# Attention kernel: each head's maxima turned alone by a 128-column stationary tile, with the order of the front and of the loop dealt anew

## The chip, the cores and the metric

The kernel runs on one core of a Trainium2 chip. The core has five engines that run side by side and wait for each other through semaphores: TensorE (PE, with its weight loads PEld), VectorE (DVE), ScalarE (ACT), GpSimd (POOL) and SyncE (SP), which issues DMAs. The metric is the device time of one execution in microseconds.

## What is computed

A layer norm with a rectifier, then masked attention over a graph of 512 nodes with 8 heads of 16 dimensions, then a projection and a residual:

```python
h = jnp.maximum(_layernorm(x, axis=-1), 0.0)
msg = h_neigh[None, :, :] + E[edge_types]          # edge_types is adj
q = (h_target @ Wq.T + bq).reshape(Bt, H, DH)      # h_target is h
k = (msg @ Wk.T + bk).reshape(Bt, Bn, H, DH)
v = (msg @ Wv.T + bv).reshape(Bt, Bn, H, DH)
scores = jnp.einsum('bhd,bnhd->bhn', q, k) / np.sqrt(DH)
scores = jnp.where(mask, -1e9, scores)             # mask: adjacency == 0
attn = softmax(scores); attn = jnp.where(mask, 0.0, attn)
out = jnp.einsum('bhn,bnhd->bhd', attn, v).reshape(Bt, d)
return x + out @ Wo.T + bo
```

Only edges that are there count, so the message of an edge is always that of type 1, and k and v need to be computed once per neighbour. x is 512 x 128, in float32.

## The kernel before, in words

There is no loop in the program: Python loops write out each engine's instructions in a fixed order, and the engines meet through semaphores. What an engine has in its queue behind a waiting instruction waits too.

**Front.** x, the packed weights and the adjacency (once by target, once by neighbour) are loaded. VectorE takes statistics of x (L426, L430), makes the normalised x (L437), TensorE transposes it (L561) with an identity that GpSimd wrote (L220 to L226), and ScalarE rectifies it. q and k are projected in float32, and each is cut into three bf16 parts (`split`): an engine writes a part, TensorE subtracts it from the float32 value in PSUM with the matrix `minus16` (`take_k_away` L569, `take_q_away` L577), the next part is taken from what is left (`take_k_part` L339, `take_q_part` L347 on ScalarE for the first half of q, L453 to L458 on VectorE for the second; k's last part is VectorE's, L471). GpSimd copies parts to further slots (L249), and SP copies them per head into `stack` (L212): 96 rows (`PAIR_ROWS`) that hold pairs of parts, so that one bf16 matmul of 96 rows gives a score at nearly float32 precision. Two more rows (`MAX_ROWS`) are for the maxima: ones on the k side (SP, L198 and L202), the negative maximum in two bf16 pieces on the q side. Heads 4 and 5, and heads 6 and 7, share a turn, and their second one uses four rows, whose first two are switched off by a tile `second` (L227 to L229).

**Loop.** For each head h and each tile t of 128 targets, TensorE computes scores by target (`score_by_target`, L621, called A here with its number 4h+t; head 0 is L609), and VectorE finds the masked maximum of each row (`find_max`, L483) over 512 neighbours. When all four tiles of a head are there, GpSimd splits the maxima in two bf16 pieces (`split_max`, L261 and L263), TensorE turns them from columns into rows (`turn_max`, L631: four matmuls per turn, stationary `max_parts`, moving `minus16`), and ScalarE places them in `stack` (`place_max`, L371). Then TensorE computes the scores again, by neighbour (`score_by_neighbour`, L655, N here, in the order of `ORDER`, place 0 to 31), this time with the maximum taken away by the extra rows; ScalarE takes the exponential into `prob` (L400). Edges that are not there are removed in one of three ways: TensorE adds a veto to the bank first (`ON_PE`, L650), VectorE subtracts the veto from the scores before the exponential (`ON_DVE`, `mask_scores`, L498), or GpSimd multiplies the probability by zero after it (`ON_POOL`, `cut`, L269). Three PSUM banks serve A, three serve N: A waits for the maximum three before it, N for the exponential or mask three before it.

**End.** `prob` is multiplied with V (16 dimensions, ones for the sum, 32 columns per head) for heads 0 to 3 in the loop (`first_product_with_v`, L672) and for heads 4 to 7 in two pieces of targets at the end (`last_product_with_v`, L682; piece 0 is three target tiles, piece 1 the last). A row of tiny values (the guard's row, `tiny_row`, `add_tiny` L550) opens each sum so that it is never zero. VectorE normalises (L518 to L522), transposes back (L531), TensorE projects (L700) and adds the residual (L692), which GpSimd prepared (`add_out_bias`, L274).

`A_BEFORE`, `TURN_AT`, `PLACED_AT`, `FIRST_AT` are tables of numbers: how many A stand ahead of each N, at which place and after how many A a turn or a product is issued, after which exponential ScalarE places a head's maxima.

## Time and profile before

| what | us |
|---|---|
| median of 2 runs (50.44 to 50.51) | 50.47 |
| the profiled execution | 50.51 |
| its span, first to last instruction | 48.8 |
| PE busy | 43.0 (88%) |
| DVE busy | 38.7 (79%) |
| ACT busy | 33.4 (68%) |
| POOL busy | 30.3 (62%) |

Busy time alone says little here, because the stretches have different limits. The chain of work that ended last is followed back from the last instruction, at each step to what released it; the timeline shows instructions of each engine in order of time, merged where they are alike. A matmul's row shows its latency; in a stream the next one starts long before it ends, so starts are compared.

### The profile page before, as it was taken

What the parts mean: (1) busy time and instruction counts of PE and PEld (TensorE: products, weight loads), DVE (VectorE), ACT (ScalarE), POOL (GpSimd) and SP (SyncE); (2) the same over time, 40 slices, a digit from 0 to 9 for tenths busy, and PEclk for the clock granted to TensorE, in tenths of its full rate; (3) what the DMA queues carried; (4) which work ended last, traced back from release to release, by engine and by line L of the source; (5) the groups of instructions that cost most, each with busy time, mean ns of one, the idle gap of its engine ahead of it and who ended that gap; (6) DMA issues with size and microseconds to landing.
All of it is one profiled execution on the core that took longest, in us unless ns stands there. A gap on an engine that the chain in (4) does not pass through costs nothing.

```text
span 48.8 us, 813 instructions
## 1 busy us (share of the span) xinstructions
PE 43.0 (88%) x245; PEld 17.1 (35%) x247; DVE 38.7 (79%) x111; ACT 33.4 (68%) x59; POOL 30.3 (62%) x51
## 2 busy tenths in 40 slices
PE   0799779989997999999999999999999999997800
PEld 0333325734416343334344143313221223275500
DVE  2103779897999999999999969997949999879400
ACT  0190657769993399898999818997999998300420
POOL 5889105099982989893999399927999980000000
PEclk9999999999999999999999999999999999999999
DMA  0679997990099999800000000000000000000032
GB/s 0 44 262 445 406 360 204 370 392 7 20 217 190 188 297 200 176 8 0 0 13 0 0 0 0 7 0 0 0 0 0 0 0 7 0 13 0 0 125 90
DMA packets 2081, 4.93 MB, mean 101 GB/s; under 512 B 264, under 2 KB 796, under 8 KB 1820
## 3 DMA queue, kind: packets, MB, share of 16 engines
q1 hardware_dynamic: 1500, 2.38, 21.0%
q10 hardware_dynamic: 576, 2.49, 13.3%
q8 instruction: 2, 0.03, 0.3%
q14 instruction: 3, 0.02, 0.1%
HBM read 3.02 MB, written 0.26 MB: 67 GB/s over the span
## 4 chain that ended last, share of the span: by engine, by line
PE 62%; DMA 13%; DVE 12%; ACT 4%; issue 3%; SPq 0%; DVEq 0%
PE ps L655 16%; PE ps L621 15%; PE ps L672 8%; DMA xt<-x_dram 8%; PE ps L682 7%; DMA stack<-split 6%; PE ps L650 4%; PE ps L631 4%; PE ps L561 2%; DVE ctxT L531 2%; DVE stats L426 2%; DVE turned_U L518 2%; DVE split L471 2%; PE ps L592 1%; DVE scaled L522 1%
## 5 line engine op out<-in xcount | busy, mean ns | idle before, releaser
L483 DVE CUSTOM_DVE_ANT_0 masked_scores<-ps,mask_b 128x512 bf16<-128x512 f32 x32 | 20.0, 686 | 0.9 <-PE ps L609 0.5
L269 POOL TENSOR_TENSOR prob<-prob,live 128x512 int32<-128x512 int32 x11 | 13.7, 1273 | 0.0
L400 ACT ACTIVATE prob<-ps 128x512 f32<-128x512 f32 x22 | 11.7, 597 | 0.9 <-PE ps L655 0.8
L655 PE MATMUL ps<-stack 98*128 98x512 bf16 (+1 forms) x32 | 10.8, 381 | 0.1
L621 PE MATMUL ps<-stack 96*128 96x512 bf16 x28 | 10.1, 381 | 0.4 <-DMA stack<-split 0.4
L498 DVE TENSOR_TENSOR masked_n<-ps,veto 128x512 f32<-128x512 f32 x10 | 6.4, 688 | 1.0 <-PE ps L655 0.9
L371 ACT ACTIVATE stack<-ps 2x512 bf16<-2x512 f32 (+1 forms) x8 | 4.6, 589 | 2.8 <-PE ps L631 2.7
L400 ACT ACTIVATE prob<-masked_n 128x512 f32<-128x512 f32 x10 | 5.9, 627 | 0.3
L655 PEld LDWEIGHTS ps<-stack 98*128 98x128 bf16 (+1 forms) x32 | 3.0, 97 | 5.5 <-DVE masked_n L498 1.5
L546 PE MATMUL ps<-ones 128*128 128x512 bf16 x9 | 3.4, 554 | 1.5 <-DVE ones L419 1.5
L621 PEld LDWEIGHTS ps<-stack 96*128 96x128 bf16 x28 | 2.6, 96 | 5.6 <-issue 1.9
L249 POOL COPY split<-split 128x512 int32<-128x512 int32 (+1 forms) x4 | 1.9, 512 | 4.2 <-ACT split L339 2.4
L682 PE MATMUL ps<-prob,V 128*32 128x384 f32 (+1 forms) x64 | 4.3, 385 | 0.0
L672 PE MATMUL ps<-prob,V 128*32 128x512 f32 x32 | 4.3, 604 | 0.0
L255 POOL TENSOR_SCALAR live<-adj_n_sb 128x512 int32<-128x512 int32 x2 | 3.9, 1931 | 0.0
L261 POOL CAST max_parts<-row_max 128x4 bf16<-128x4 f32 (+1 forms) x6 | 1.3, 209 | 4.0 <-DVE row_max L483 3.9
L609 PE MATMUL ps<-k_head,q 128*128 128x512 f32 x8 | 3.6, 592 | 0.0
L408 ACT ACTIVATE y<-ps 128x384 f32<-128x384 f32 (+1 forms) x2 | 0.8, 384 | 3.9 <-PE ps L700 3.9
L650 PE MATMUL ps<-veto,minus 128*128 128x512 bf16 x9 | 3.4, 381 | 0.0
L327 ACT ACT_TABLE_LOAD x1 | 1.3, 1283 | 2.2 <-issue 2.2
L483 DVE DVE_READ_ACCUMULATOR2_ANT row_max<- 128x1 f32 x32 | 2.6, 83 | 0.0
L682 PEld LDWEIGHTS ps<-prob,V 128*32 128x32 f32 x64 | 1.6, 109 | 2.2 <-issue 1.2
(75 smaller groups left out, 55.3 us busy)
## 6 DMA issues: line engine op xcount, KB each, us to landing
stack<-split SPq DMA_DIRECT2D x8, 192.0 KB, 3.9
adj_b_sb<-adj_b_dram ACTq DMA_DIRECT2D x1, 1024.0 KB, 7.1
adj_n_sb<-adj_n_dram ACTq DMA_DIRECT2D x1, 1024.0 KB, 10.4
pk<-pack_k_dram ACTq DMA_DIRECT2D x1, 322.0 KB, 4.0
xt<-x_dram SPq DMA_DIRECT2D x1, 256.0 KB, 3.8
pw<-pack_w_dram SPq DMA_DIRECT2D x1, 192.0 KB, 5.0
out_dram<-y SPq DMA_DIRECT2D x1, 192.0 KB, 1.9
brow<-bias_rows_dram SPq DMA_DIRECT2D x1, 128.0 KB, 8.3
```

The lines of the kernel that those rows point to most:

```text
L255: nc.gpsimd.tensor_scalar(live[:, LIVE_TILES.index(t), :], adj_n_sb[:, t * B:(t + 1) * B], 0.0, 0.0, ALU.is_equal, ALU.is_equal).then_inc( ...
L269: nc.gpsimd.tensor_tensor(bits, bits, live[:, LIVE_TILES.index(t), :], ALU.mult).then_inc(cut_done, 1)
L371: nc.scalar.activation(stack[PAIR_ROWS:rows_of(h), h, SIDE["q"], :], ps[PAIR_ROWS:rows_of(h), MAX_BANK, :], ACT.Copy).then_inc(max_placed, 1)
L400: nc.scalar.activation(prob[:, h, t, :], scores, ACT.Exp, scale=DH ** -0.5).then_inc(exp_done, 1)
L483: nc.vector.tensor_tensor_reduce(out=masked_scores[:, k % len(A_BANKS), :], in0=ps[:, A_BANKS[k % len(A_BANKS)], :], in1=mask_b[:, t, :], ...
L498: nc.vector.tensor_tensor(masked_n[:, ON_DVE.index((h, t)), :], ps[:, B_BANKS[k % len(B_BANKS)], :], veto[:, t, :], ALU.subtract).then_inc ...
L609: nc.tensor.matmul(ps[:, bank, :], q32[:, t * P:(t + 1) * P], k_head_0[:, :], start=True, stop=True).then_inc(scores_b, 1)
L621: nc.tensor.matmul(ps[:, A_BANKS[k % len(A_BANKS)], :], stack[0:PAIR_ROWS, h, SIDE["q"], t * P:(t + 1) * P], stack[0:PAIR_ROWS, h, SIDE["k ...
L650: nc.tensor.matmul(bank, minus16[:, :], veto[:, t, :], start=True, stop=False)
L655: nc.tensor.matmul(bank, stack[0:rows_of(h), h, SIDE["k"], t * P:(t + 1) * P], stack[0:rows_of(h), h, SIDE["q"], :], start=(h, t) not in O ...
L672: last = nc.tensor.matmul(ps[j * CT:(j + 1) * CT, ACC_BANK, :], V[:, t, j, :], prob[:, j, t, :], start=False, stop=t == V_FIRST[-1], tile_ ...
L682: last = nc.tensor.matmul(ps[j * CT:(j + 1) * CT, TAIL_ACC[i], 0:tiles * P], V[:, t, HG + j, :], prob[:, HG + j, t, first * P:(first + til ...
```

## The change

- GpSimd writes the guard's row right after `eps`; `second` goes, and with it one of SP's DMAs; the two others become one over all heads.
- Every head is turned alone (8 turns instead of 6). The stationary tile of a turn is 128 columns wide: `max_parts` gets a row of 128 columns for each turn and target tile, of which two hold the maxima and the others zeros. VectorE zeroes it once, right after `ones`.
- k's last part is taken by ScalarE, between q's second and third; `mask_b(1)` moves behind q's parts on VectorE; `take_q_away(0, (0,))` goes ahead of `project_v((0, 1))`; `copy_v` goes ahead of `place_max(0)`.
- GpSimd's queue is dealt anew, with the residual's bias last. VectorE masks nine tiles instead of ten, TensorE vetoes twelve instead of eleven; one of VectorE's masks (place 18) stands between its maxima 27 and 28.
- The order of the loop, of the products with V and of the end is new: all last products now stand behind the last N.

```diff
-ON_POOL = [(0, 1), (1, 3), (0, 3), (2, 1), (1, 1), (3, 1), (3, 3), (2, 3), (4, 3), (5, 1), (4, 1)]
-ON_DVE = ORDER[22:32]
+ON_POOL = [(0, 1), (1, 1), (1, 3), (0, 3), (3, 3), (2, 3), (3, 1), (2, 1), (5, 1), (4, 1), (4, 3)]
+ON_DVE = [ORDER[18]] + [ORDER[24]] + [ORDER[23]] + ORDER[25:29] + ORDER[30:32]
-A_BEFORE = (9, 10, 10, 13, 14, 14, 17, 17, 18, 19, 21, 22, 23, 23, 24, 28, 29, 30, 30, 30)
-TURNS = ((0,), (1,), (2,), (3,), (4, 5), (6, 7))
-TURN_AT = ((0, 7), (3, 11), (6, 15), (10, 20), (15, 26), (23, 32))
-PLACED_AT = {1: 2, 2: 5, 3: 9, 4: 14, 5: 16, 6: 21, 7: 21}
-V_FIRST, V_LAST = (0, 2, 1, 3), ((0, 1, 2, 3), (0, 1, 3, 2))
-FIRST_AT = ((15, 25), (20, 32), (24, 32), (27, 32))
+A_BEFORE = (9, 9, 10, 12, 13, 14, 16, 17, 17, 19, 20, 20, 21, 23, 23, 25, 26, 27, 27, 28, 29, 31)
+TURNS = ((0,), (1,), (2,), (3,), (4,), (5,), (6,), (7,))
+TURN_AT = ((0, 7), (3, 11), (6, 15), (10, 19), (14, 23), (18, 27), (22, 32), (25, 32))
+PLACED_AT = {1: 2, 2: 5, 3: 9, 4: 13, 5: 17, 6: 20, 7: 22}
+V_FIRST, V_LAST = (2, 0, 3, 1), ((0, 1, 2, 3), (3, 0, 2, 1))
+FIRST_AT = ((20, 28), (22, 32), (25, 32), (29, 32))
...
-        max_parts = sb("max_parts", [P, H, MAX_ROWS, BT], bf16)
+        max_parts = sb("max_parts", [P, len(TURNS), BT, P], bf16)
...
             nc.gpsimd.memset(eps[:, :], EPS).then_inc(eps_set, 1)
+            nc.gpsimd.memset(tiny_row[:, :], 0.0).then_inc(tiny_zero, 1)
...
+            pool.wait_ge(tiny_zero, 1)
+            nc.gpsimd.memset(tiny_row[:, DH:P:CT], TINY).then_inc(tiny_set, 1)
...
-            nc.gpsimd.memset(second[:, :], 1.0).then_inc(second_ones, 1)
-            pool.wait_ge(second_ones, 1)
-            nc.gpsimd.affine_select(out=second[:, :], in_=second[:, :], compare_op=ALU.is_ge, fill=0.0, base=-MAX_ROWS,
...
+                end = PAIR_ROWS + MAX_ROWS * len(TURNS[turn])
+                high, low = (max_parts[:, turn, :, PAIR_ROWS + row:end:MAX_ROWS].rearrange("p t h -> p h t")
+                             for row in range(MAX_ROWS))
...
-            add_out_bias()
+            make_live(1)
             split_max(0)
             make_live(3)
             split_max(1)
-            make_live(1)
+            add_v_bias()
             split_max(2)
-            add_v_bias()
+            pool.wait_ge(live_ready, 1)
+            cut(0, 1)
             split_max(3)
+            cut(1, 1)
+            split_max(4)
             pool.wait_ge(live_ready, 2)
...
             take_k_part(1)
             take_q_part(1)
+            take_k_part(2)
             take_q_part(2)
...
             make_even_vetoes()
+            copy_v()
             place_max(0)
-            copy_v()
...
             nc.vector.memset(ones[:, :], 1.0).then_inc(ones_set, 1)
+            nc.vector.memset(max_parts[:, :, :, :], 0.0).then_inc(max_parts_zero, 1)
...
-            dve.wait_ge(k_part_taken, 2)
-            nc.vector.tensor_scalar(split[:, HOME["k"][2], SIDE["k"], :], ps[:, K_BANK, :], bk_col, None, ALU.add).then_inc(
-                k_part_ready, 1)
             take_q_part(2)
+            make_mask_b(1)
...
                 for t in range(BT):
-                    turned = nc.tensor.matmul(ps[rows, MAX_BANK, t * P:(t + 1) * P],
-                                              max_parts[:, first:last + 1, :, t].rearrange("p h r -> p (h r)"), minus16[:, :],
-                                              start=True, stop=True)
+                    last = nc.tensor.matmul(ps[:, MAX_BANK, t * P:(t + 1) * P], max_parts[:, turn, t, :], minus16[:, :],
+                                            start=True, stop=True)
...
-            score_places(0, 28)
+            score_places(0, 26)
             pe.wait_ge(max_found, H * BT)
             for i in range(len(PIECES)):
                 add_tiny(TAIL_ACC[i], PIECES[i][1] * P)
-            score_places(29, 29)
+            score_places(27, 31)
             last_product_with_v(0, 0)
-            score_places(30, 30)
-            last_product_with_v(1, 0)
-            score_places(31, 31)
             last_product_with_v(0, 1)
             last_product_with_v(0, 2)
             last_product_with_v(0, 3)
...
```

In TensorE's new order the turns stand between these matmuls (v is a veto, T a turn, F a first product): ... T3 A19 v N10 N11 A20 v N12 A21 A22 N13 T4 v N14 A23 A24 N15 A25 v N16 A26 N17 T5 N18 A27 N19 F2 A28 v N20 A29 A30 N21 A31 T6 F0 v N22 N23 N24 T7 F3 N25 N26, two guard rows, N27 N28 F1 v N29 N30 N31, and then the last products.

## Rows read from the trace of the kernel before

**Rows 1.** Chain that ended last, front: start us, us, what.

```profile
0.80 3.78 DMA xt<-x_dram
...
4.60 0.88 DVE stats L426 x4
...
10.71 0.75 DVE split L471
11.46 0.40 DVE split L458
```

**Rows 2.** Timeline of VectorE, front: start us, us, engine, line, operation, tiles, count [idle].

```profile
0.97 0.48 DVE L419 MEMSET ones<- 128x512 bf16 x1 [0.97 <-PEq L781]
3.88 0.17 DVE L422 TENSOR_REDUCE is_head<-head_rows 128x1 f32<-128x16 f32 x1 [2.43 <-POOL head_rows L234]
```

**Rows 3.** Instructions grouped by line and shape: last, busy us, mean ns | idle.

```profile
L522 DVE TENSOR_TENSOR scaled<-turned_U,recip 128x256 f32<-128x256 f32 x1 | 0.4, 425 | 0.0
...
L522 DVE TENSOR_TENSOR scaled<-turned_U,recip 128x64 f32<-128x64 f32 x1 | 0.2, 225 | 0.0
L220 POOL MEMSET ident<- 128x128 bf16 x1 | 0.2, 205 | 0.0
...
L221 POOL MEMSET ident<- 128x128 f32 x1 | 0.2, 201 | 0.0
```

**Rows 4.** Timeline of ScalarE, two parts of k and q.

```profile
9.54 0.69 ACT L339 ACTIVATE split<-ps,pk 128x512 bf16<-128x512 f32 x1
10.11 0.48 ACT L347 ACTIVATE split<-ps,pk 128x256 bf16<-128x256 f32 x1
```

**Rows 5.** Timeline of TensorE's matmuls, around turn 3 and the first product with V.

```profile
23.33 0.38 PE L621 MATMUL ps<-stack 96*128 96x512 bf16 x1
...
23.76 0.38 PE L621 MATMUL ps<-stack 96*128 96x512 bf16 x1
24.07 0.38 PE L631 MATMUL ps<-minus,max_parts 128*2 128x128 bf16 x4
24.39 0.39 PE L621 MATMUL ps<-stack 96*128 96x512 bf16 x1
...
27.02 0.38 PE L621 MATMUL ps<-stack 96*128 96x512 bf16 x1
27.33 1.07 PE L672 MATMUL ps<-prob,V 128*32 128x512 f32 x8
28.32 0.39 PE L621 MATMUL ps<-stack 96*128 96x512 bf16 x1
```

**Rows 6.** Weight loads of 128 and of 2 columns, grouped by line and shape.

```profile
L655 PEld LDWEIGHTS ps<-stack 98*128 98x128 bf16 x24 | 2.3, 97 | 3.8 <-issue 0.8 <-DVE masked_n L498 0.6 <-ACT prob L400 0.5
...
L631 PEld LDWEIGHTS ps<-minus,max_parts 128*2 128x2 bf16 x16 | 0.8, 82 | 1.7 <-POOL max_parts L263 1.3 <-issue 0.4
```

**Rows 7.** Timeline of VectorE (and last ScalarE) in loop and end.

```profile
22.19 0.69 DVE L483 CUSTOM_DVE_ANT_0 masked_scores<-ps,mask_b 128x512 bf16<-128x512 f32 x1
...
22.80 0.69 DVE L483 CUSTOM_DVE_ANT_0 masked_scores<-ps,mask_b 128x512 bf16<-128x512 f32 x1
...
33.06 0.76 DVE L492 TENSOR_SCALAR veto<-adj_n_sb 128x512 bf16<-128x512 int32 x2
...
35.74 6.17 ACT L400 ACTIVATE prob<-masked_n 128x512 f32<-128x512 f32 x10
...
35.99 5.25 DVE L498 TENSOR_TENSOR masked_n<-ps,veto 128x512 f32<-128x512 f32 x8 [0.63 <-PE ps L655]
```

**Rows 8.** Timeline of GpSimd: end of a split, and the last cuts.

```profile
23.21 0.20 POOL L263 TENSOR_TENSOR max_parts<-row_max,max_parts 128x4 bf16<-128x4 f32 x1
...
33.84 6.22 POOL L269 TENSOR_TENSOR prob<-prob,live 128x512 int32<-128x512 int32 x5
```

**Rows 9.** Chain that ended last, the last products with V.

```profile
40.52 1.43 PE ps L682 x16
...
41.96 0.90 PE ps L682 x8
```

More of the change, by code:

```diff
@@ L130, in gnn_kernel @@
         ones = sb("ones", [P, 512], bf16)
-        second = sb("second", [2 * MAX_ROWS, B], bf16)
         q32 = sb("q32", [P, B])
@@ L196, in _ @@
             sp.wait_ge(ones_set, 1)
-            for heads, count in ((slice(0, ALONE), ALONE), (PAIRED_FIRST, PAIRS)):
-                sp.dma_start(stack[PAIR_ROWS:PAIR_ROWS + MAX_ROWS, heads, SIDE["k"], :],
-                             ones[0:MAX_ROWS, :].rearrange("p (h n) -> p h n", h=1).to_broadcast([MAX_ROWS, count, N])
-                             ).then_inc(ones_loaded, 16)
-            sp.wait_ge(second_set, 1)
-            sp.dma_start(stack[PAIR_ROWS:PAIR_ROWS + 2 * MAX_ROWS, PAIRED_SECOND, SIDE["k"], :],
-                         second[:, :].rearrange("p (h n) -> p h n", h=1).to_broadcast([2 * MAX_ROWS, PAIRS, N])
+            sp.dma_start(stack[PAIR_ROWS:PAIR_ROWS + MAX_ROWS, :, SIDE["k"], :],
+                         ones[0:MAX_ROWS, :].rearrange("p (h n) -> p h n", h=1).to_broadcast([MAX_ROWS, H, N])
                          ).then_inc(ones_loaded, 16)
@@ L237, in _ @@
             nc.gpsimd.memset(veto_bias[:, :], VETO).then_inc(veto_bias_set, 1)
-            nc.gpsimd.memset(tiny_row[:, :], 0.0).then_inc(tiny_zero, 1)
-            pool.wait_ge(tiny_zero, 1)
-            nc.gpsimd.memset(tiny_row[:, DH:P:CT], TINY).then_inc(tiny_set, 1)
             def copy_slots(name, n, ready):
@@ L504, in _ @@
                     make_mask_b(2)
-            for k in range(4, 32):
-                find_max(k // BT, k % BT)
-            make_odd_veto(3)
-            make_odd_veto(1)
-            dve.wait_ge(veto_even_ready, 1)
-            dve.wait_ge(veto_odd_ready, 2)
-            for tile in ORDER[22:32]:
-                mask_scores(*tile)
             def normalise(step, bank, g, first, tiles):
@@ L533, in turn_back @@
                                         "p k c -> p (k c)")).then_inc(ctx_ready, 1)
+            for k in range(4, 28):
+                find_max(k // BT, k % BT)
+            dve.wait_ge(veto_even_ready, 1)
+            mask_scores(*ORDER[18])
+            for k in range(28, 32):
+                find_max(k // BT, k % BT)
+            make_odd_veto(1)
+            make_odd_veto(3)
+            dve.wait_ge(veto_odd_ready, 2)
+            mask_scores(*ORDER[24])
+            mask_scores(*ORDER[23])
+            mask_scores(*ORDER[25])
+            mask_scores(*ORDER[26])
+            mask_scores(*ORDER[27])
+            mask_scores(*ORDER[28])
+            mask_scores(*ORDER[30])
+            mask_scores(*ORDER[31])
             normalise(0, ACC_BANK, 0, 0, BT)
-            for i in range(len(PIECES)):
-                normalise(1 + i, TAIL_ACC[i], 1, *PIECES[i])
-                turn_back(i)
+            normalise(1, TAIL_ACC[0], 1, *PIECES[0])
+            turn_back(0)
+            normalise(2, TAIL_ACC[1], 1, *PIECES[1])
+            turn_back(1)
         @block.tensor
@@ L624, in turn_max @@
             def turn_max(turn):
-                first, last = TURNS[turn][0], TURNS[turn][-1]
-                rows = slice(PAIR_ROWS, PAIR_ROWS + MAX_ROWS * len(TURNS[turn]))
                 pe.wait_ge(max_split, turn + 1)
                 if turn >= 1:
-                    pe.wait_ge(max_placed, first)
+                    pe.wait_ge(max_placed, TURNS[turn][0])
                 for t in range(BT):
-                    turned = nc.tensor.matmul(ps[rows, MAX_BANK, t * P:(t + 1) * P],
-                                              max_parts[:, first:last + 1, :, t].rearrange("p h r -> p (h r)"), minus16[:, :],
-                                              start=True, stop=True)
-                turned.then_inc(max_turned, 1)
+                    last = nc.tensor.matmul(ps[:, MAX_BANK, t * P:(t + 1) * P], max_parts[:, turn, t, :], minus16[:, :],
+                                            start=True, stop=True)
+                last.then_inc(max_turned, 1)
             def score_by_neighbour(k):
@@ L741, in _ @@
             last_product_with_v(0, 3)
+            last_product_with_v(1, 3)
+            last_product_with_v(1, 0)
+            last_product_with_v(1, 2)
             last_product_with_v(1, 1)
-            last_product_with_v(1, 3)
-            last_product_with_v(1, 2)
             pe.wait_ge(u_turned, 1)
@@ L748, in _ @@
                 add_resid(i)
-            for i in range(len(PIECES)):
-                project_out(i)
+            project_out(0)
+            project_out(1)
 def kernel(x, adj, L0_gnn_h_neigh, L0_gnn_Wq, L0_gnn_bq, L0_gnn_Wk, L0_gnn_bk, L0_gnn_Wv, L0_gnn_bv, L0_gnn_Wo,
```

39 lines of the change are left out of this document (19 added, 20 removed).

## The prediction

> **What bounds the kernel now.** I read the chain of work that ended last, in order of time, and then each engine's timeline along it. The profiled execution took 50.51 us, of which 48.8 us are its span and 1.7 us lie around it; the median of the runs is 50.47 us, 0.04 less. The sum below is made against 50.51.
>
> The chain has three stretches. In the front [rows 1] it waits for x, which lands at 4.58, and then runs through VectorE's statistics at 4.60 and the cutting of q and k into parts, whose last two pieces are both VectorE's (10.71 and 11.46), to the copies into `stack`. Nothing on it between 4.60 and 11.86 has cover: whatever makes the statistics late makes everything late.
>
> In the loop the chain is all TensorE. A 512-column matmul follows the one before it after 0.22 us (23.33 to 23.76 in two steps), but from the matmul at 23.76 to the next one behind a turn of maxima it is 0.63 us, so that a turn costs 0.41 us. The four turning matmuls stand only 0.054 us apart (0.38 us for the four, less 0.22 for one, over three steps), so 0.22 us of a turn is streaming, and 0.19 is lost: 0.09 ahead of the first (23.98 to 24.07) and 0.10 behind the last [rows 5]. The maxima had been split since 23.41 [rows 8], so this is no wait for them. A product with V costs 1.08 us in the same way (27.02 to 28.32, less 0.22) [rows 5]. VectorE is busy beside it: a maximum each 0.61 us, two vetoes from 33.06, and then the masked scores at 0.656 us each (5.25 us for eight), with ScalarE's exponentials behind them at 0.62 us each [rows 7]. GpSimd's last five cuts take 6.22 us, 1.24 each, and end at 40.06 [rows 8].
>
> At the end TensorE multiplies piece 0 with V, 0.715 us per neighbour tile, and the last of these four starts at 41.96, when the last exponential is there [rows 9]. From there on the kernel is one chain that the change does not touch; so I follow when that last product starts.
>
> **The front, part by part.** The costly line is an addition: VectorE zeroes `max_parts` (a memset right behind L419), 8 x 4 x 128 = 4096 elements of a partition, between its `ones` and the statistics. The nearest row is `ones` itself: 512 elements in 0.485 us, ending at 1.455 [rows 2]. Eight times that is 3.88 us. VectorE's price of an element, free of the fixed part, is in the two products of L522: 256 elements in 425 ns and 64 in 225, so 200 ns for 192, or 1.04 ns each [rows 3]; 4096 of them are 4.27 us. The lowest bound is half the elements, if the zeros were written as 4-byte words: 2.13 us. I take 4.27, since a fill streams its elements as those products do. It then ends at 1.455 + 4.27 = 5.72. The reduction that makes `is_head_0`, 0.17 us [rows 2], is queued behind it, and the statistics behind that: 5.91 instead of 4.60, so 1.31 us late. With 3.88 us it is 0.92 us, with 2.13 us the fill ends at 3.59 and x covers it. Behind the statistics are queued the normalised x, `k_head_0`, the masks and the second half of q's parts; TensorE, ScalarE and the stack copies all wait for these, so the delay passes through whole.
>
> Here the Trainium skill bears: "VectorE: DVE Perf Modes", section "Zero memsets can be issued as uint32 (trn2)", says that a memset takes one cycle per element whatever the type, which at that page's 0.96 GHz would be an estimated 4.27 us. The row of `ones`, 0.95 ns an element, is a little under it; by the row the sum would be 0.39 us lower than by the page.
>
> Gains in the front: k's third part moves from VectorE to ScalarE. TensorE's second subtraction is done at 10.68 (VectorE starts on it at 10.71 [rows 1]); ScalarE takes 0.69 us for such a part [rows 4], to 11.40, and the next piece, q's, can start about 0.12 us before that ends, as the one at 10.11 did behind the part of 9.54 to 10.23 [rows 4]; with 0.48 us it ends at 11.76. VectorE, free of k, ends its q part by 11.7. Before, the last piece ended at 11.86 [rows 1]. Gain 0.09 us; with no overlap of the two 0.0. ScalarE's exponential table and vetoes come 0.3 us later, in its wait for the first turn.
>
> At nothing: GpSimd's guard row moves before the identities and delays them by about 0.3 us, but the transposes need those only after the normalised x; without its cover that would cost 0.3. The `second` tile and its DMA go, and SP's two ones DMAs become one: SP then waits for the last part of the split, at 11.86, anyway. `mask_b(1)` moves behind q's parts, into VectorE's wait for the first scores. The bias on x goes to the end of GpSimd's queue (cuts end at about 40.2, 1.44 us more is 41.6; TensorE asks for it after its last product, past 42). ScalarE's copy of V goes ahead of the first placing, into its wait for that turn.
>
> **The loop.** Eight turns instead of six, each with a load of 128 columns. Loads of 2 columns take 82 ns, of 128 columns in the same type 97 [rows 6], and the 82 ns loads already run at a step of 54 ns, so only the extra 15 ns of a load can show. If leaving the narrow tile takes the 0.19 us away, a turn is between 4 x 54 = 0.22 and 4 x 69 = 0.28 us; if it does not, it stays at 0.41. I take 0.25, since all other 128-column loads in the loop cause no gap.
>
> By this, eight turns are 2.0 us against 2.46 for six. Against that, the Trainium skill, "TensorE: Matmul & The Clock Gate", section "Back-to-back issue gap", gives some 81 ns for a pair of load and 128-column matmul in a real stream, an estimated 0.32 us per turn; by that, eight turns would be an estimated 2.6 us, and the sum some 51.3 us, on the way to the second rival. No row here shows such a pair.
>
> Walk, on the times of before, the front left aside. VectorE's maxima come at their 0.61 us: head 3 is known at 22.88, head 4 at 25.3, head 5 at 27.8 [rows 7]. GpSimd's split adds about 0.5 us (its second step ends at 23.41 [rows 8]) and the signal 0.1, so the turns can start at 23.5, 26.0 and 28.4. Between two of these turns TensorE now has ten 512-column matmuls and a turn, 2.18 + 0.25 = 2.43 us against VectorE's 2.44: both keep step. From 28.4: turn 5, three matmuls and the product with tile 2 bring it to 30.4; A28, veto, N20, A29, A30, N21 to 31.7, where A31 finds its bank free (maximum 28 ends at 31.5, because VectorE first masks place 18 at 30.15). Turn 6 and the product with tile 0: 33.3; four matmuls: 34.15. Head 7's maxima are ready at 33.3, split by 34.0, so turn 7 goes at 34.15. Product with tile 3, N25 at 35.55, N26, the two guard rows (0.4), N27 and N28 at 36.65, product with tile 1, veto, N29 to N31 at 38.7. With no product between these places now, piece 0 starts at 39.0, and three tiles of 0.715 put the last at 41.15.
>
> Its other conditions: VectorE's masks, nine instead of ten, with two waits of together 0.7 us end at 40.2, the exponential at 40.85; the cuts end at 34.0 + 5 x 1.24 = 40.2. TensorE ends last, by 0.3 us. 41.96 - 41.15 = 0.81 us gained. With 0.41 us a turn, TensorE falls 0.16 us behind at every head and the last product starts at about 42.05: 0.1 us lost. With 0.22, the exponential holds it at 40.85 at the earliest: 1.1 gained.
>
> **Sum.** 50.51 + 1.31 - 0.09 - 0.81 = 50.92 us.
>
> **Rivals.** First, the zeros cost half or less: 50.51 - 0.09 - 0.81 = 49.61 us. It decides if the fill ends before 4.4. For it: nothing in the trace shows VectorE filling zeros. Against: GpSimd fills zeros into 128 two-byte elements in 205 ns and into 128 four-byte ones in 201 [rows 3], so there no words are packed. The Trainium skill, in the section on zero memsets named above, says that such fills can be issued in 4-byte form; it does not say that this one is.
>
> Second, on the slow side: the turn keeps its 0.41 us, because what is lost around it comes from the short streams and their loads and not from the narrow tile. Then the loop gives nothing: 50.51 + 1.31 - 0.09 + 0.1 = 51.83 us. Over 2% slower begins at a turn of about 0.35. For it: no row shows a turn without the loss. Against it: half of the loss lies ahead of the turn's first matmul, before any short stream has run, and what differs there from the loop's other places is the tile of 2 columns.
>
> Third, the fill goes at the row's 3.88 us and the loop at its best: 50.51 + 0.92 - 0.09 - 1.1 = 50.24 us, no change.
>
> **Chances.** Forecast 0.45, first rival 0.28, second 0.15, third 0.12. The forecast's own range, 0.92 to 1.31 for the fill and 0.28 down to 0.22 for the turn, is 50.4 to 51.2 where not both are at their best. To leave out no more than 2 in 10 the whole range is 49.4 to 51.7: the first rival is within it but for its best end, the second is at its edge. A measurement tells about 2% of this kernel from no change, so below 49.46 and above 51.48: faster 0.09 (the first rival with cheaper turns), slower 0.17 (the second and a little of the forecast), same 0.74.
>
> **What would show it.** The row of the fill and, above all, the start of the statistics: 5.9 for the forecast, 4.6 for the first rival. The step across a turn: 0.47 us from the matmul ahead to the one behind for the forecast, 0.63 for the second rival. The last piece of the split 7.2 us after the statistics began. The start of the last product of piece 0, 36.5 us after that of the statistics, against 37.4 before. If VectorE's queue does not hold the statistics back, or if the loop waits for something not walked here, as a place of a maximum, the forecast is wrong.

## The result: 2.2% faster, and which row was read wrongly

The changed kernel takes 49.62 us (median), the kernel before 50.57 us beside it; the ratio is 0.978, 95% interval 0.974 to 0.983. That is the first rival's time (49.61 us), not the forecast's (50.92 us). The profiled execution took 49.57 us, its span is 47.8 us. Some executions of most kernels here took some 0.5 to 1.2 us longer, which in the profiles that show it is lost ahead of VectorE's first maximum; ratios leave them out, and such a profile (a star in the table below) is compared from its last maximum on.

First the timeline of VectorE in the front, of the kernel after (start us, us, engine, line, operation, tiles, count, idle time before). It answers to [rows 2] and to the statistics in [rows 1].

```profile
0.89 0.48 DVE L414 MEMSET ones<- 128x512 bf16 x1 [0.89 <-PEq L779]
1.75 1.76 DVE L415 MEMSET max_parts<- 128x2048 uint32 x1 [0.38 <-issue]
3.44 0.11 DVE L418 TENSOR_REDUCE is_head<-head_rows 128x1 f32<-128x16 f32 x1
4.55 0.87 DVE L422 BATCH_NORM_STATS2 stats<-xt 128x6 f32<-128x128 f32 x4 [1.01 <-DMA xt<-x_dram]
```

The source writes 4096 zeros of two bytes; the row says 2048 elements of type uint32. From the end of `ones` (1.37) to the next instruction (3.44) it holds VectorE 2.07 us, 1.01 ns an element, and then VectorE still waits 1.01 us for x. The statistics start at 4.55 (4.60 before): the fill is hidden and costs nothing.

Next TensorE's matmuls around turn 3, and the last two turns, of the kernel after, as in [rows 5].

```profile
23.14 0.38 PE L655 MATMUL ps<-stack 98*128 98x512 bf16 x1
23.39 0.40 PE L630 MATMUL ps<-minus,max_parts 128*128 128x128 bf16 x4
23.63 0.38 PE L622 MATMUL ps<-stack 96*128 96x512 bf16 x1
...
31.98 0.39 PE L630 MATMUL ps<-minus,max_parts 128*128 128x128 bf16 x4
...
33.52 0.81 PE L655 MATMUL ps<-stack 98*128 98x512 bf16 x3
34.25 0.40 PE L630 MATMUL ps<-minus,max_parts 128*128 128x128 bf16 x4
```

The step across the turn is 23.63 - 23.14 = 0.49 us (0.63 before, 0.47 forecast). The four turning matmuls stand (0.40 - 0.22) / 3 = 0.06 us apart, with loads of 128 columns between them.

The end of VectorE's queue and of GpSimd's, of the kernel after, as in [rows 7, 8]:

```profile
33.36 0.76 DVE L485 TENSOR_SCALAR veto<-adj_n_sb 128x512 bf16<-128x512 int32 x2
34.44 1.29 DVE L491 TENSOR_TENSOR masked_n<-ps,veto 128x512 f32<-128x512 f32 x2 [0.32 <-PE ps L655]
36.00 2.48 DVE L491 TENSOR_TENSOR masked_n<-ps,veto 128x512 f32<-128x512 f32 x4 [0.27 <-PE ps L655]
38.92 1.29 DVE L491 TENSOR_TENSOR masked_n<-ps,veto 128x512 f32<-128x512 f32 x2 [0.44 <-PE ps L655]
...
41.16 0.77 DVE L506 TENSOR_TENSOR scaled<-turned_U,recip 128x256 f32<-128x256 f32 x1
```

```profile
34.13 6.25 POOL L260 TENSOR_TENSOR prob<-prob,live 128x512 int32<-128x512 int32 x5
40.33 1.32 POOL L265 TENSOR_TENSOR resid<-xt,brow 128x512 f32<-128x512 f32 x1
```

Behind its last maximum VectorE now vetoes and masks from 33.36 to 40.21, where it was from 33.06 to 41.24 before. Last come TensorE's matmuls of the products with V at the end, ScalarE's last exponentials, and TensorE's load for the last product of piece 0 (with what it waited for), as in [rows 9]:

```profile
39.03 3.66 PE L682 MATMUL ps<-prob,V 128*32 128x384 f32 x64
39.66 1.21 ACT L395 ACTIVATE prob<-masked_n 128x512 f32<-128x512 f32 x2
40.93 0.19 PEld L682 LDWEIGHTS ps<-prob,V 128*32 128x32 f32 x8 [0.45 <-ACT prob L395]
```

This load starts at 40.93, when the last exponential has ended (40.87): 36.38 us after the statistics, against 37.36 before. TensorE's matmuls lose nothing by the wait, for all 64 stand in one row without a gap. VectorE comes from its last two masks (38.92) through the normalising of heads 0 to 3 and is free for piece 0 at 41.9, about when piece 0 is ready (40.93, and the 0.90 us that this product took before [rows 9]). So three engines meet at the end within some 0.1 us. The chain that ended last now runs through VectorE from 38.92 on; its shares by engine, on the page of after (before: PE 62%, DVE 12%):

```profile
PE 56%; DVE 20%; DMA 8%; ACT 8%; issue 3%; DVEq 0%
```

### The profile page after: what moved, and what is told of

Same layout as the page of the kernel before. It is cut to its first block, busy times and chain, and to the rows that moved or that the text cites. A ratio compares the mean times of both kernels' runs of the same rounds, so it can differ in the third digit from the quotient of the medians.

```text
span 47.8 us, 834 instructions
## 1 busy us (share of the span) xinstructions
PE 42.4 (89%) x253; PEld 17.8 (37%) x256; DVE 39.1 (82%) x110; ACT 33.8 (71%) x60; POOL 30.0 (63%) x53
## 4 chain that ended last, share of the span: by engine, by line
PE 56%; DVE 20%; DMA 8%; ACT 8%; issue 3%; DVEq 0%
PE ps L655 15%; PE ps L622 10%; PE ps L672 8%; DMA xt<-x_dram 8%; PE ps L610 7%; DVE masked_scores L476 4%; PE ps L630 4%; PE ps L650 3%; ACT prob L395 3%; DVE turned_U L502 3%; DVE scaled L506 3%; DVE masked_n L491 3%; PE ps L562 2%; DVE ctxT L515 2%; DVE stats L422 2%
## 5 line engine op out<-in xcount | busy, mean ns | idle before, releaser
L655 PE MATMUL ps<-stack 98*128 98x512 bf16 x32 | 11.0, 381 | 0.3 <-issue 0.2
L491 DVE TENSOR_TENSOR masked_n<-ps,veto 128x512 f32<-128x512 f32 x9 | 5.8, 685 | 1.0 <-PE ps L655 1.0
L395 ACT ACTIVATE prob<-masked_n 128x512 f32<-128x512 f32 x9 | 5.2, 624 | 1.1 <-DVE masked_n L491 1.1
L547 PE MATMUL ps<-ones 128*128 128x512 bf16 x9 | 4.0, 631 | 1.4 <-DVE ones L414 1.4
L366 ACT ACTIVATE stack<-ps 2x512 bf16<-2x512 f32 x8 | 4.7, 590 | 0.4
L655 PEld LDWEIGHTS ps<-stack 98*128 98x128 bf16 x32 | 3.1, 97 | 5.1 <-ACT stack L366 1.2
L253 POOL CAST max_parts<-row_max 128x4 bf16<-128x4 f32 x8 | 1.7, 218 | 4.6 <-DVE row_max L476 4.5
L682 PE MATMUL ps<-prob,V 128*32 128x384 f32 (+1 forms) x64 | 3.7, 381 | 0.0
L630 PE MATMUL ps<-minus,max_parts 128*128 128x128 bf16 x32 | 3.1, 220 | 0.0
L630 PEld LDWEIGHTS ps<-minus,max_parts 128*128 128x128 bf16 x32 | 2.0, 97 | 2.4 <-POOL max_parts L255 2.2
```

What stands on the lines that cost most here:

```text
L366: nc.scalar.activation(stack[PAIR_ROWS:rows_of(h), h, SIDE["q"], :], ps[PAIR_ROWS:rows_of(h), MAX_BANK, :], ACT.Copy).then_inc(max_placed, 1)
L395: nc.scalar.activation(prob[:, h, t, :], scores, ACT.Exp, scale=DH ** -0.5).then_inc(exp_done, 1)
L491: nc.vector.tensor_tensor(masked_n[:, ON_DVE.index((h, t)), :], ps[:, B_BANKS[k % len(B_BANKS)], :], veto[:, t, :], ALU.subtract).then_inc ...
L630: last = nc.tensor.matmul(ps[:, MAX_BANK, t * P:(t + 1) * P], max_parts[:, turn, t, :], minus16[:, :], start=True, stop=True)
L655: nc.tensor.matmul(bank, stack[0:rows_of(h), h, SIDE["k"], t * P:(t + 1) * P], stack[0:rows_of(h), h, SIDE["q"], :], start=(h, t) not in O ...
```

## The experiments

Each row of this table is one kernel. "To the last maximum" is the time from the start of the statistics to the end of VectorE's last maximum (the start of the row that reads it out), "behind it" from there to the start of the last y, both in the profile. A star marks the profiles named in the section on the result; their first value says nothing about the edit.

| kernel | ratio to before, 95% interval | to the last maximum | behind it |
|---|---|---|---|
| before | 1 | 28.46 | 13.27 |
| after | 0.978 (0.974 to 0.983) | 28.81 | 11.98 |
| zeros as 4096 ones | 1.005 (1.001 to 1.009) | 30.21* | 11.97 |
| ones as 2048 words | none, 49.20 and 50.06* us | 29.42* | 11.97 |
| after, narrow turns | 0.990 (0.977 to 1.003) | 29.16 | 11.90 |
| before, wide turns | 0.998 (0.993 to 1.003) | 28.33 | 13.28 |
| after, old order | 1.041 (1.032 to 1.051) | 28.71 | 14.74 |
| after, one mask more | 0.983 (0.977 to 0.989) | 29.63* | 12.11 |
| after, products between | 1.001 (0.996 to 1.005) | 28.80 | 12.91 |
| after, two narrow turns | 0.980 (0.974 to 0.986) | 28.80 | 11.94 |
| before, products last | 0.995 (0.990 to 0.999) | 28.43 | 13.05 |
| before, eight masks | 1.011 (1.006 to 1.016) | 29.44* | 13.93 |
| before, both edits | 1.004 (0.998 to 1.009) | 28.89* | 13.49 |
| after, k on VectorE | none, one execution: 49.63 us | 28.94 | 11.97 |

### What the fill costs, and why

The changed kernel with ones in place of zeros:

```diff
-            nc.vector.memset(max_parts[:, :, :, :], 0.0).then_inc(max_parts_zero, 1)
+            nc.vector.memset(max_parts[:, :, :, :], 1.0).then_inc(max_parts_zero, 1)
```

> The changed kernel, but VectorE fills max_parts with 1.0 instead of 0.0. The columns that this alters give rows of PSUM that nobody reads. A fill of ones cannot be written as words of zeros, so it has 4096 two-byte elements instead of 2048 four-byte ones. Theory A (a fill costs one element per 1.04 ns, and the forecast failed only in the number of elements): the statistics begin at about 5.9 instead of 4.55, everything behind them is 1.3 us late, and the time is about 50.9 us, 1.007 of the kernel before. Rival B (a fill of this size is cheap or hidden whatever its elements are): no change, about 49.6 us, 0.978.

Its timeline of VectorE in the front:

```profile
2.18 3.47 DVE L415 MEMSET max_parts<- 128x4096 bf16 x1 [0.80 <-issue]
5.57 0.11 DVE L418 TENSOR_REDUCE is_head<-head_rows 128x1 f32<-128x16 f32 x1
5.60 0.86 DVE L422 BATCH_NORM_STATS2 stats<-xt 128x6 f32<-128x128 f32 x4
```

Now the row has 4096 elements. From the end of `ones` (1.37 here too) to 5.57 VectorE is held 4.20 us, 1.03 ns an element, and the statistics start 1.05 us later than in after. The forecast's price of an element (1.04 ns) was right, and theory A holds. The whole kernel lost 1.35 us by the ratios (1.005 less 0.978, of 50.57), with an uncertainty of 0.3; and since x lands at different times (in the thirteen other profiles the statistics start between 4.26 and 4.60, at 4.46 on average), 1.05 us is at the low end of the delay. The profiled execution (52.01 us) shows a way in which more can be lost. First a row of its timeline of TensorE, then one of its windows (window, length, then busy time of PE, PEld, DVE, ACT and POOL with their instructions, granted clock, DMA share, GB/s):

```profile
8.02 0.30 PE L562 MATMUL ps<-ident,xn 128*128 128x128 f32 x1 [1.04 <-DVE xn L433]
```

```profile
10.00:12.00 2.00, 2.00 (x7) 1.17 (x6) 0.53 (x2) 0.85 (x3) 0.00 (x0) 0.50 0.34 142
```

TensorE had waited 1.04 us for the normalised x, and its granted clock then fell to 0.50 (1.2 instead of 2.4 GHz) from about 9.5 to 12.5 us; after has 1.00 there, and a wait of 0.16 us in that place. That the wait brought the fall is read from their order; no run tests it.

The second edit writes the same ones as 2048 four-byte elements:

```diff
-            nc.vector.memset(max_parts[:, :, :, :], 0.0).then_inc(max_parts_zero, 1)
+            nc.vector.memset(max_parts[:, :, :, :].bitcast(f32), 1.0).then_inc(max_parts_zero, 1)
```

> The changed kernel, but the fill writes max_parts as 2048 four-byte elements of value 1.0 (again only columns that nobody reads are altered). Theory A (the number of elements sets the price, not the value zero): the row shows 128x2048, the statistics begin at 4.55, and the time is that of the changed kernel, about 49.6 us, 0.978. Rival B (zeros are written faster than other values): the fill lasts longer than the wait for x, the statistics begin later than 4.6, up to 5.9, and the time is up to 50.9 us.

Its timeline of VectorE:

```profile
1.76 1.76 DVE L415 MEMSET max_parts<- 128x2048 f32 x1 [0.38 <-issue]
3.44 0.11 DVE L418 TENSOR_REDUCE is_head<-head_rows 128x1 f32<-128x16 f32 x1
```

The row is the same to 0.01 us with another value and type, as theory A said: it is the number of elements that costs, and nothing about zero is cheap in itself.

### What the wide tile brings

The changed kernel with a stationary tile of only the two columns that are needed:

```diff
-                    last = nc.tensor.matmul(ps[:, MAX_BANK, t * P:(t + 1) * P], max_parts[:, turn, t, :], minus16[:, :],
+                    last = nc.tensor.matmul(ps[PAIR_ROWS:PAIR_ROWS + MAX_ROWS, MAX_BANK, t * P:(t + 1) * P],
+                                            max_parts[:, turn, t, PAIR_ROWS:PAIR_ROWS + MAX_ROWS], minus16[:, :],
```

> The changed kernel, but each turning matmul takes only the two columns that hold the maxima as its stationary tile (rows 96 and 97 of PSUM), as before; the fill and the order of the loop stay. Theory A (the narrow tile costs 0.17 to 0.19 us around each turn, and TensorE keeps step with VectorE's maxima only without that): from the matmul ahead of a turn to the one behind it 0.63 us instead of 0.47 where no wait stands there, and the last product of piece 0 starts 0.5 to 0.9 us later, about 50.3 us, 0.995 of the kernel before. Rival B (VectorE's maxima pace the loop, so a slower turn is absorbed): less than 0.2 us, about 49.7 us, 0.982.

Its timeline of TensorE's matmuls, at turn 3 and at turn 6 with the product behind it:

```profile
23.05 0.38 PE L656 MATMUL ps<-stack 98*128 98x512 bf16 x1
23.36 0.38 PE L630 MATMUL ps<-minus,max_parts 128*2 128x128 bf16 x4
23.68 0.39 PE L622 MATMUL ps<-stack 96*128 96x512 bf16 x1
...
32.25 0.22 PE L630 MATMUL ps<-minus,max_parts 128*2 128x128 bf16 x1
32.27 0.63 PE L673 MATMUL ps<-prob,V 128*32 128x512 f32 x3
32.31 0.33 PE L630 MATMUL ps<-minus,max_parts 128*2 128x128 bf16 x3
```

The step is 0.63 us again, with the same loss ahead of and behind the turn: it is the narrow tile that loses it, as the forecast took it. But eight such turns cost 0.35 us up to the last maximum and 0.27 us in all in the profile, more than rival B's 0.2, less than theory A's 0.5 and far from the 0.9 us that the second rival of the prediction priced. (By the ratios it is 0.6 us, with an uncertainty as large: the run has four executions.) Where a narrow turn stands ahead of a product with V (32-column tiles) the two are interleaved, and nothing is lost: from the matmul ahead of turn 6 to the one behind the product it is 1.49 us, with the wide tile 1.54.

The other way round, the kernel before with its six turns made by 128 columns (each turn's parts in a tile of 128 columns that VectorE zeroes as after; pairs, order and masks stay):

```diff
...
-                    turned = nc.tensor.matmul(ps[rows, MAX_BANK, t * P:(t + 1) * P],
-                                              max_parts[:, first:last + 1, :, t].rearrange("p h r -> p (h r)"), minus16[:, :],
...
+                    last = nc.tensor.matmul(ps[:, MAX_BANK, t * P:(t + 1) * P], max_parts[:, turn, t, :], minus16[:, :],
...
```

> The kernel before, with its six turns, its front and its order, but with stationary tiles of 128 columns for the turns (zeros elsewhere, written by VectorE behind ones, 3072 two-byte elements or 1536 words). Theory A (the wide tile alone takes 0.17 us off each turn and TensorE is the bound): up to 6 x 0.17 = 1.0 us, of which some is lost to waits for maxima that it now reaches too early; I expect 0.3 to 0.8 us, about 49.9 us, 0.989. Rival B (the gain is that of the new order, and the tile gives nothing without it): within 0.1 us of the kernel before, 1.000.

It takes 0.12 us less from the statistics to the last y (41.61 against 41.73), and the interval of its ratio includes 1: near rival B's value, not theory A's. So in the profiles the tile by itself is worth 0.1 us in the old order and 0.3 in the new one; neither ratio can tell that from nothing.

Last, the narrow tile for turns 6 and 7 alone, where it interleaves, with the product of tile 2 one place later:

```diff
-FIRST_AT = ((20, 28), (22, 32), (25, 32), (29, 32))
+FIRST_AT = ((20, 29), (22, 32), (25, 32), (29, 32))
...
+                    rows = slice(PAIR_ROWS, PAIR_ROWS + MAX_ROWS) if turn >= H - 2 else slice(0, P)
```

> The changed kernel with two edits that the traces suggest: turns 6 and 7, which stand right ahead of a product with V, take the two-column tile again (in the run with narrow tiles the turn and the product interleaved there, and the pair took 0.05 to 0.15 us less than wide tile and product), and the first product stands behind A28 instead of ahead of it, so that VectorE does not wait 0.16 us for A28. Theory A: 0.1 to 0.3 us less than the changed kernel, about 49.4 us, 0.974 of the kernel before. Rival B (another engine holds the end): the same as the changed kernel, 49.6 us, 0.978.

From the statistics to the last y it takes 0.05 us less in the profile, and the ratio (0.980) can't be told from that of after (0.978). Here are its rows of GpSimd's last addition and of VectorE's first product at the end:

```profile
40.27 1.33 POOL L265 TENSOR_TENSOR resid<-xt,brow 128x512 f32<-128x512 f32 x1
40.95 0.94 DVE L506 TENSOR_TENSOR scaled<-turned_U,recip 128x256 f32<-128x256 f32 x1
```

Up to the last products the edits did gain 0.16 us: these start 34.32 us after the statistics (38.82), against 34.48 in after. But VectorE's product, which took 0.77 us beside GpSimd's addition in after, took 0.94 us here and ended no earlier, 37.4 us after the statistics in both. Most of the gain was lost there.

### Where the loop's 0.9 us come from

The changed front, the wide tile and the heads turned one by one, in the old order of TensorE, with products between the last scores and ten masks behind the maxima:

```diff
-ON_DVE = [ORDER[18]] + [ORDER[24]] + [ORDER[23]] + ORDER[25:29] + ORDER[30:32]
+ON_DVE = ORDER[22:32]
-TURN_AT = ((0, 7), (3, 11), (6, 15), (10, 19), (14, 23), (18, 27), (22, 32), (25, 32))
+TURN_AT = ((0, 7), (3, 11), (6, 15), (10, 20), (14, 23), (16, 29), (20, 32), (23, 32))
...
```

> The changed kernel with its front, its GpSimd queue, its eight wide turns and every head turned alone, but with the order of TensorE's loop as in the kernel before (how many A ahead of each N, the places of the products, two last products between the last N), and with VectorE's ten masks behind all its maxima instead of nine, one of them early. Measured from the start of the statistics to the end of the last activation, the kernel before takes 42.0 us, the one before with wide turns 41.9, the changed one 41.1. Theory A (the gain is that of the order and of the masks): about 41.8, a time of about 50.3 us, 0.996. Rival B (the gain comes from turning the last four heads alone): about 41.3, 49.8 us, 0.985.

Its timeline of VectorE behind the vetoes, of ScalarE around the placing of head 6, and of TensorE at turn 7:

```profile
34.96 0.69 DVE L491 TENSOR_TENSOR masked_n<-ps,veto 128x512 f32<-128x512 f32 x1 [1.04 <-PE ps L646]
36.43 0.69 DVE L491 TENSOR_TENSOR masked_n<-ps,veto 128x512 f32<-128x512 f32 x1 [0.77 <-PE ps L646]
```

```profile
34.43 0.60 ACT L395 ACTIVATE prob<-ps 128x512 f32<-128x512 f32 x1 [0.99 <-PE ps L646]
35.05 0.59 ACT L366 ACTIVATE stack<-ps 2x512 bf16<-2x512 f32 x1
35.79 0.38 PE L621 MATMUL ps<-minus,max_parts 128*128 128x128 bf16 x4 [0.96 <-ACT stack L366]
```

This is neither theory's value: 4% slower than before. All turns use one bank, so turn 7 waits 0.96 us until ScalarE has placed head 6. That placing stands in ScalarE's queue behind an exponential that itself waited 0.99 us for its scores. VectorE, which had waited 1.04 us for place 22, then waits 0.77 us for place 23, whose scores stand behind this turn. Heads turned alone in the old places cost 1.5 us behind the last maximum (14.74 against 13.27). The run doesn't tell the place of the products from the number of masks; the next ones do.

The changed kernel with place 29 masked by VectorE again instead of vetoed on TensorE:

```diff
...
+            mask_scores(*ORDER[29])
```

> The changed kernel, but the tile of place 29 is masked by VectorE instead of vetoed by TensorE, so ten masks instead of nine. Theory A (VectorE with its masks paces the last stretch, and the last exponential holds the last product of piece 0): VectorE's last mask ends 0.5 to 0.7 us later, and the end 0.4 to 0.6 us later, about 50.1 us, 0.990. Rival B (TensorE alone paces it and gains the veto's 0.22 us): up to 0.1 us faster or the same, 49.5 us, 0.977.

Its timelines of VectorE and of TensorE's loads, where those of after have 0.44 and 0.45 us of idle:

```profile
36.57 4.38 DVE L491 TENSOR_TENSOR masked_n<-ps,veto 128x512 f32<-128x512 f32 x7 [0.28 <-PE ps L656]
```

```profile
41.67 0.16 PEld L683 LDWEIGHTS ps<-prob,V 128*32 128x32 f32 x8 [0.79 <-ACT prob L395]
```

The mask takes 0.65 us but costs 0.13 (12.11 against 11.98), less than theory A's 0.4 to 0.6, since after waits 0.44 us ahead of its last two masks anyway; that wait is gone here. The ratios (0.983 and 0.978) can't tell the two apart.

The changed kernel with the first last product of each piece between the last scores, where before had them:

```diff
-            score_places(27, 31)
+            score_places(27, 29)
             last_product_with_v(0, 0)
+            score_places(30, 30)
+            last_product_with_v(1, 0)
+            score_places(31, 31)
...
```

> The changed kernel, but the first last product of piece 0 stands between N29 and N30, and that of piece 1 between N30 and N31, as in the kernel before. Theory A (with the products behind the last N, VectorE's last masks and the exponentials run beside them; between, they make N30 and N31 0.9 and 1.35 us late, and masks and exponentials after them): the last product of piece 0 starts 0.5 to 0.8 us later, about 50.2 us, 0.992. Rival B (the same work on TensorE in another order): less than 0.2 us, 49.7 us, 0.981.

Its timelines of VectorE's last two masks and of TensorE's loads around them:

```profile
39.52 1.37 DVE L491 TENSOR_TENSOR masked_n<-ps,veto 128x512 f32<-128x512 f32 x2 [1.33 <-PE ps L655]
```

```profile
38.30 0.16 PEld L682 LDWEIGHTS ps<-prob,V 128*32 128x32 f32 x8 [0.43 <-ACT prob L395]
...
41.60 0.16 PEld L682 LDWEIGHTS ps<-prob,V 128*32 128x32 f32 x8 [0.71 <-ACT prob L395]
```

The whole gain is gone (ratio 1.00), more than theory A's 0.5 to 0.8 us. The product waits for an exponential (0.43 us), the scores of places 30 and 31 queue behind it, and VectorE, through with its other masks, waits 1.33 us for them instead of 0.44.

Then the kernel before with one edit, the other and both. Its first two last products moved behind N31:

```diff
-            score_places(29, 29)
+            score_places(29, 31)
             last_product_with_v(0, 0)
-            score_places(30, 30)
             last_product_with_v(1, 0)
-            score_places(31, 31)
```

> The kernel before, with its first two last products behind N31 instead of between N29, N30 and N31; the ten masks of VectorE stay. From the start of the statistics to that of the last y the kernel before takes 41.73 us, the changed kernel 40.79, and the changed kernel with its products between the last scores 41.71. Theory A (products behind the last scores and two masks fewer on VectorE belong together; neither brings the gain alone, because the ten masks run back to back to 41.24 us and the exponentials follow them): 41.6 to 41.75, 50.4 to 50.6 us. Theory B (the place of the products is the whole gain): 40.8 to 41.0, 49.6 to 49.8 us. Theory C (the gain needs the heads turned alone): 41.6 to 41.75 here too, and then also in the run with both edits.

Its timeline of TensorE's loads, at place 31:

```profile
39.13 0.10 PEld L655 LDWEIGHTS ps<-stack 100*128 100x128 bf16 x1 [0.50 <-DVE masked_n L498]
```

Behind the last maximum it takes 13.05 us against 13.27: 0.2 us, ratio 0.995, near theory A and far from theory B. With ten masks TensorE, freed of the product, waits for VectorE to empty a bank; VectorE is late enough to hide products between the last scores.

Places 22 and 29 vetoed on TensorE, eight masks left:

```diff
-ON_DVE = ORDER[22:32]
+ON_DVE = ORDER[23:29] + ORDER[30:32]
...
```

> The kernel before, with places 22 and 29 vetoed on TensorE instead of masked on VectorE (eight masks behind the maxima), the products still between the last scores. Theory A (two edits that belong together): 41.3 to 41.7 us from the statistics to the last y, 50.2 to 50.6 us. Theory B (the place of the products is all): 41.7. Theory C (heads alone are needed): 41.5 to 41.75. A value near 40.8 would say that the masks alone are the gain.

Its timeline of VectorE behind its maxima, and that of TensorE's matmuls; last a row of VectorE of the kernel before:

```profile
33.89 0.76 DVE L492 TENSOR_SCALAR veto<-adj_n_sb 128x512 bf16<-128x512 int32 x2
35.75 0.69 DVE L498 TENSOR_TENSOR masked_n<-ps,veto 128x512 f32<-128x512 f32 x1 [1.10 <-PE ps L655]
36.97 1.97 DVE L498 TENSOR_TENSOR masked_n<-ps,veto 128x512 f32<-128x512 f32 x3 [0.53 <-PE ps L655]
```

```profile
34.91 0.39 PE L631 MATMUL ps<-minus,max_parts 128*4 128x128 bf16 x4
35.23 0.39 PE L655 MATMUL ps<-stack 100*128 100x512 bf16 x1
```

```profile
34.07 1.30 DVE L498 TENSOR_TENSOR masked_n<-ps,veto 128x512 f32<-128x512 f32 x2 [0.25 <-PE ps L655]
```

Two masks fewer make it slower, by 0.66 us behind the last maximum, which no theory had. Heads 6 and 7 are turned together, so after the very last maximum (34.91), and place 23 stands behind that turn (35.23). Before, VectorE masked place 22 meanwhile (34.07); now it stands idle 1.10 us there and 0.53 at place 24.

Both edits together, the two diffs above in one kernel:

> The kernel before, with both edits: eight masks behind the maxima and all last products behind N31; its pairs of heads, its narrow stationary tile and its order of turns stay. Theory A: most of the 0.94 us, so 40.8 to 41.1 us from the statistics to the last y and 49.6 to 49.9 us. Theory B (products alone): the same here, and the same already with the ten masks. Theory C (heads turned alone are needed for it): 41.5 us or more, 50.3 us or more.

Its timeline of ScalarE around the placing of heads 6 and 7, and of TensorE's loads for places 25 and 26:

```profile
35.00 1.07 ACT L371 ACTIVATE stack<-ps 2x512 bf16<-2x512 f32 x2
36.10 0.60 ACT L400 ACTIVATE prob<-ps 128x512 f32<-128x512 f32 x1
36.74 0.11 PEld L655 LDWEIGHTS ps<-stack 100*128 100x128 bf16 x2 [0.58 <-ACT prob L400]
```

It takes 13.49 us behind the last maximum, and its ratio is 1.004: the theory that these two edits are the gain falls, and theory C stands as far as it goes. VectorE's two waits (1.10 and 0.53 us) are there again, and TensorE waits as well. Place 25 needs the bank of place 22. Before, VectorE's mask emptied that bank. Here ScalarE's exponential does (36.10), and it stands in ScalarE's queue behind the placing of heads 6 and 7, so TensorE's load waits 0.58 us.

The changed kernel has something that this one lacks: head 6 is known earlier and turned alone at 31.98, so that two masked places (23 and 24) stand ahead of the last turn at 34.25, and VectorE starts on them 0.32 us after its vetoes. Its exponential of place 22 (33.94) also runs ahead of the placing of the last head (34.68). With that cover fewer masks are a gain, and with fewer masks the place of the products decides. Shown is that the products' place is needed in after, and that it and the masks do not suffice in before. What the missing part is stays open: the turn of head 6 alone is read from the waits, but the paired kernel with place 23 ahead of its turn, or with its placings one exponential later, might do as well, and it also lacks the wide tile, the mask between the maxima and GpSimd's new queue. None of these was tried.

### k's third part

The changed kernel with this part on VectorE, as before:

```diff
-            take_k_part(2)
...
+            dve.wait_ge(k_part_taken, 2)
+            nc.vector.tensor_scalar(split[:, HOME["k"][2], SIDE["k"], :], ps[:, K_BANK, :], bk_col, None, ALU.add).then_inc(
+                k_part_ready, 1)
```

> The changed kernel with k's third part back on VectorE. The forecast priced the move to ScalarE at 0.09 us. Theory A (it is worth that): the split's last piece ends 7.28 to 7.32 us after the start of the statistics, against 7.21 in the changed kernel. Theory B (worth nothing, since q's parts end last on VectorE): 7.19 to 7.23 us.

The last piece of the split and the start of SP's copies into `stack`, first of the kernel after, then of this one:

```profile
11.29 0.47 ACT L341 ACTIVATE split<-ps,pk 128x256 bf16<-128x256 f32 x1
11.90 4.57 SPq L203 DMA_DIRECT2D stack<-split  x6
```

```profile
11.30 0.47 DVE L453 TENSOR_SCALAR split<-ps,pk 128x256 bf16<-128x256 f32 x1
11.94 4.55 SPq L203 DMA_DIRECT2D stack<-split  x6
```

The rows end at 11.76 and 11.77, which is 7.21 and 7.29 us after the statistics (4.55 and 4.48): theory A. The copies start 7.35 and 7.46 us after them, and the last maximum ends 0.13 us later (28.94 against 28.81). It is one execution, but the four other profiles with the front of after and without a star start their copies at 7.34 or 7.35 us, so 0.11 us stands clear of their scatter. The move is worth about what the forecast said.

## Why the prediction was wrong, step by step

- **The fill, +1.31 us: wrong, and all of the error.** This is the step that failed. The price of an element was right (1.04 ns against 1.03 and 1.01 measured), the overlap with x was right, and so was the lowest bound: 2.13 us, against 2.07. Wrong was the count, 4096 for 2048, so that a term of nothing stood in the sum at 1.31 us. The prediction argued against packed zeros from GpSimd's rows, where equal counts take equal times whatever the type [rows 3]; but these were another engine's, and no row showed VectorE filling zeros. With 1.31 taken out the sum is 49.61 us, and 49.62 was measured. That time lies in the whole range (49.4 to 51.7) only because the range took in the first rival; the forecast's own range began at 50.4, and it had the kernel slower. That zero fills can be issued in 4-byte form, as "VectorE: DVE Perf Modes", section "Zero memsets can be issued as uint32 (trn2)", of the Trainium skill says, is what the trace of after shows: the row reads 128x2048 uint32.
- **k's part, -0.09 us: right for the move, 0.11 by the run.** The whole front gained less: the copies into `stack` start 7.35 us after the statistics, 7.41 before. The forecast had nothing for TensorE's new order there: its second subtraction from k starts 5.74 us after the statistics (10.29), 5.68 before (10.28).
- **The turn, 0.25 us: right.** The step across it is 0.49 us (0.47 forecast), and with the narrow tile 0.63, as forecast. The 81 ns a pair of "TensorE: Matmul & The Clock Gate", section "Back-to-back issue gap", of the Trainium skill are not borne out: 0.06 us a pair here, four in a row.
- **The loop, -0.81 us: right in its path, a little small.** The load for the last product of piece 0 started 36.38 us after the statistics, forecast 36.5, and 37.36 before: 0.98 us, of which 0.06 is the front's. The walk forecast these products from 39.0 on, and they started at 39.03; then it took 0.715 us a tile, from a row that runs to the end of its last matmul [rows 9], and the loads of after come 0.65 us a tile (39.38, 40.03). TensorE was to end last by 0.3 us. Its matmuls do run on without a gap, but the exponential (forecast 40.85, ended 40.87) and VectorE's queue come within some 0.1 us of them.
- **The second rival's price, 0.9 us: wrong, 0.3 by the run.** Its step was that TensorE falls behind at every head by what a turn costs more. With narrow tiles the loop up to the last maximum lost 0.35 us in eight turns of 0.14 us more each, 1.1 in sum; the rest was hidden, in part because turns interleave with products. So the forecast also credited the cheap turn with too much. Without it most of the gain stays in the profile; without the new place of the last products, which the walk contained but did not price by itself, all of it is gone.
- **Covers.** Right for the guard row, the DMAs, `mask_b(1)` and the copy of V: no wait appears there. The bias on x was hidden as to its end (41.65), but VectorE's product beside it took 0.77 us instead of 0.42; it ended at 41.93, about when piece 0 was ready, so nothing shows here. It is no free place, though: in the run with two narrow turns it cost 0.1 us.
- **The third rival** had the fill at 3.88 us, which did not come true, and the loop held by the exponential, which came within some 0.1 us of TensorE.

## What to carry to other kernels

Price a fill by the elements that the engine is given, not by those of the source, and look for a row of the same engine and the same value before a row of another engine is used against a bound. Where cases differ by one such count, their chances should stand near each other. A queue that masks or copies at the end of a loop can hide work between its suppliers; shorten it, and that work has to move too: in the kernel before neither edit showed its worth alone, one of them alone made it slower, and both together gave nothing without the rest of the new order.

## What the runs showed of the hardware

- A fill on VectorE goes by its number of elements, about 1.0 ns each whether of two or four bytes, and the fill of bf16 zeros was issued as half as many uint32. The row of a long fill is shorter than the time for which the engine is held: 1.76 for 2.07 us, 3.47 for 4.20 with the gap ahead of it.
- A turn by 2 columns loses 0.09 us ahead of it and 0.10 behind it between matmuls with a stationary tile of 128 columns, and nothing beside products with one of 32 columns, with which it interleaves; a turn by 128 columns loses some 0.03 us (the step of 0.49 us, less 0.22 and four times 0.06).
- A wait of 1.04 us of TensorE in the front was followed, in one profiled execution, by a granted clock of 0.50 for some 3 us (9.5 to 12.5).
- VectorE's product of two operands took 0.77 us beside GpSimd's addition, 0.42 without it [rows 3]. In the seven profiles in which the two run side by side it takes 0.58 to 0.94 us and ends 0.28 or 0.29 us behind the addition, whenever it began. "SBUF — State Buffer", section "SBUF: two separate sides", of the Trainium skill has a VectorE instruction with two inputs in SBUF and a GpSimd instruction that reads SBUF wait for each other; the seven rows agree with that.
